# Order of loads in the distance stage: two quarters queued behind the first planes, two parts queued in the second mix

## The diff under test

The loads of quarters 1 and 3 (the 2nd and 4th) used to be queued by GpSimd back to back, right behind the four part stores. Now GpSimd first waits until the planes of group 0 have landed, then queues quarter 1's load, then, after quarter 1 is normalised, its store, and then quarter 3's load. The loads of parts 0 and 1 of quarter 0 are issued by SyncE at the start of the second mix instead of at its end; parts 2 and 3 are loaded where they were. No computation changes.

```diff
@@ SyncE
+                def load_part(j):
+                    sp.dma_start(xs[0].rearrange("p (r a) c -> p r (a c)", a=2)[:, 4 * j:4 * j + 4, :],
+                                 pairs(x1d, 4 * j, 4)).then_inc(S[f"x1_loaded{j}"], 16)
+
                 for hp in range(2):
...
                     load_v()
                     end_phase(sp, QKV0 + 2 * hp)
+                    if hp:
+                        load_part(0)
+                        load_part(1)
                     for j in range(9):
...
                     end_phase(sp, MIX0 + 2 * hp)
-
-                def x1_part(j):
-                    return xs[0].rearrange("p (r a) c -> p r (a c)", a=2)[:, 4 * j:4 * j + 4, :]
-
-                for j in range(4):
-                    sp.dma_start(x1_part(j), pairs(x1d, 4 * j, 4)).then_inc(S[f"x1_loaded{j}"], 16)
+                load_part(2)
+                load_part(3)
@@ GpSimd
                     pool.dma_start(pairs(xnd[PAD:PAD + IMG], 4 * j, 4),
                                    quarter(0)[:, 4 * j:4 * j + 4, :]).then_inc(S[f"part_stored{j}"], 16)
+                pool.wait_ge(S["fk_loaded0"], 48)
                 x1_quarter(1)
+                store_normed(1, 5)
                 x1_quarter(3)
-                store_normed(1, 5)
                 store_base(0)
```

## What the kernel has to compute

```python
# x: (8, 128, 128, 192) f32; _gn is a group norm over 32 groups of 6 channels
x = x + _L0_conv_ref(_gn(x), qkv_w, dw_w, proj_w, temperature)   # qkv, depthwise 3x3, attention, projection
x = x + _L1_conv_ref(_gn(x))

def _L1_conv_ref(feature):            # the array is read as (B=8, 128 channels, 128 rows, 192 columns)
    G, K = 16, 3                      # 16 groups of 8 channels
    ...
    motif = patches...                # 9 shifted windows per channel, 126 x 190 each
    gram = jnp.einsum('bgjcl,bgjdl->bgjcd', motif, motif)
    sq = jnp.einsum('bgjcl,bgjcl->bgjc', motif, motif)
    d2 = sq[..., :, None] + sq[..., None, :] - 2.0 * gram
    nn_idx = jnp.argmin(jnp.where(eye, jnp.inf, d2), axis=-1)
    u_max = jnp.max(nn_idx, axis=-1)
    c_max = jnp.sum(nn_idx == u_max[..., None], axis=-1)
    motif_nn = jnp.take_along_axis(motif, u_max[..., None, None], axis=3)
    term = jnp.floor(motif * motif_nn * c_max[..., None, None] / Cg)
    out_ser = motif * batch_mask + term
    ...                               # folded back: each window is added at its shift
```

## The kernel as it stood

| | |
|---|---|
| time before, median of 3 (lowest, highest) | 17037.91 us (17033.9, 17052.85) |
| the profiled execution's own time | 17018.02 us |
| its span | 17016.3 us |
| mean granted TensorE clock | 0.869 |
| busy: PE / PEld | 14400.4 us (85%) / 9220.7 us (54%) |
| busy: DVE / ACT / POOL | 11031.9 us (65%) / 5596.6 us (33%) / 2622.5 us (15%) |
| DMA, mean over the span | 121 GB/s |
| chain that ended last | PE 60%, DMA 16%, DVE 13%, issue 7%, ACT 1%, POOL 1% |

### Profiler output for the unedited kernel

The page is one execution under the profiler, slowest core; times in us unless marked ns, Lnnn a source line. Parts: engine busy times, 40 slices in busy tenths (PEclk is TensorE's granted clock), DMA queues, the critical chain, the costliest instruction groups (busy, mean ns, idle before and its releaser), DMA issues.

```text
span 17016.3 us, 192403 instructions
## 1 busy us (share of the span) xinstructions
PE 14400.4 (85%) x75496; PEld 9220.7 (54%) x75496; DVE 11031.9 (65%) x18667; ACT 5596.6 (33%) x8880; POOL 2622.5 (15%) x1901
## 2 busy tenths in 40 slices
PE   8878899788997889978889788897888978889788
PEld 3566435664356643566435664356643566445664
DVE  8645876458764587645876458764587745877458
ACT  3323333233332333333333333333333323333333
POOL 0011300113001130011400113001130012300123
PEclk9879998789987899879998789987898878988789
DMA  2256612566125661256622566225662166621665
GB/s 74 71 141 184 152 51 71 144 182 154 50 70 146 180 156 50 68 153 175 154 52 65 159 170 154 53 65 167 165 149 56 62 173 163 147 53 62 177 166 142
DMA packets 1057368, 2054.29 MB, mean 121 GB/s; under 512 B 49186, under 2 KB 796066, under 8 KB 1056420
## 3 DMA queue, kind: packets, MB, share of 16 engines
q1 hardware_dynamic: 891556, 1192.13, 27.8%
q0 software_dynamic: 164864, 849.43, 18.2%
HBM read 1502.39 MB, written 503.32 MB: 118 GB/s over the span
## 4 chain that ended last, share of the span: by engine, by line
PE 60%; DMA 16%; DVE 13%; issue 7%; ACT 1%; POOL 1%; SPq 1%; POOLq 0%; DVEq 0%; ACTq 0%
PE bank L1221 18%; DMA arena<-x_normed,idxr 12%; PE bank L1335 11%; PE bank L1244 7%; PE bank L1285 5%; PE bank L1266 5%; DVE arena L1134 5%; DVE arena L1123 4%; PE bank L1253 4%; DMA arena<-x_normed 2%; PE bank L1315 2%; PE bank L1375 1%; DVE arena L1148 1%; PE bank L1294 1%; PE bank L1297 1%
## 5 line engine op out<-in xcount | busy, mean ns | idle before, releaser
L1375 PE MATMUL bank<-arena,cst 128*128 128x380 f32 x9120 | 3400.9, 519 | 801.1 <-DVE arena L1134 800.9
L930 DVE SCALAR_TENSOR_TENSOR arena<-arena,dwt 128x512 f32<-128x512 f32 x5376 | 3593.8, 746 | 0.0
L1221 PE MATMUL bank<-arena,diag 128*128 128x512 f32 x6912 | 3061.0, 597 | 0.0
L1375 PEld LDWEIGHTS bank<-arena,cst 128*128 128x128 f32 x9120 | 1808.8, 204 | 1978.2 <-DVE arena L1134 920.9
L826 ACT ACTIVATE arena<-arena 128x1520 f32<-128x1520 f32 (+2 forms) x1152 | 1670.7, 1452 | 3454.7 <-DVE arena L1123 3349.1
L1123 DVE SCALAR_TENSOR_TENSOR arena<-arena,small 128x1520 f32<-128x1520 f32 (+2 forms) x1152 | 2009.0, 1775 | 877.3 <-DMA arena<-x_normed,idxr 659.1
L1335 PE MATMUL bank<-arena 126*120 126x216 f32 x9728 | 1923.1, 360 | 622.3 <-ACT arena L801 399.1
L1221 PEld LDWEIGHTS bank<-arena,diag 128*128 128x128 f32 x6912 | 1278.4, 189 | 1776.6 <-issue 1770.1
L1335 PEld LDWEIGHTS bank<-arena 126*120 126x120 f32 x9728 | 1844.7, 191 | 672.3 <-issue 632.4
L640 POOL DMA_INDIRECT arena<-x_normed,idxr x896 | 1583.3, 1767 | 2809.1 <-DVE arena L1123 2700.3
L1134 DVE SCALAR_TENSOR_TENSOR arena<-arena 128x1520 bf16<-128x1520 f32 (+2 forms) x1152 | 1931.9, 1711 | 14.6 <-ACT arena L826 12.2
(11 more groups left out here) (167 smaller groups left out, 11783.2 us busy)
## 6 DMA issues: line engine op xcount, KB each, us to landing
arena<-x_normed SPq DMA_DIRECT2D x384, 756.0 KB
arena<-x_rows SPq DMA_DIRECT2D x160, 768.0 KB, 6.9
v_pieces<-arena SPq DMA_DIRECT2D x128, 768.0 KB, 3.3
arena<-v_pieces SPq DMA_DIRECT2D x192, 512.0 KB, 16.8
arena<-in_x SPq DMA_DIRECT2D x128, 768.0 KB, 5.7
x_rows<-arena SPq DMA_DIRECT2D x128, 768.0 KB, 3.9
x_rows<-arena POOLq DMA_DIRECT2D x32, 3072.0 KB, 14.2
arena<-in_x POOLq DMA_DIRECT2D x32, 3072.0 KB, 14.8
```

Of the source, the lines that this page charges most:

```text
L930: ins = nc.vector.scalar_tensor_tensor(a, tap(t, j), dwt[:, t, j:j + 1], a, ALU.mult, ALU.add)
L1221: last = mm(bank[6 + q % 2][:, :], diag[:, t - 6, j, :], pre[:, t, j // 3:j // 3 + 4, j % 3:j % 3 + 128], start=(j == 0), stop=(j == 8))
L1375: last = mm(dst, wgt, rows(src)[:, a:z, kj:kj + WM], start=False, stop=(k == 8), skip_group_check=True)
```

## Expected

DMA engines were taken to bound the kernel where the change acts: 15 us gained at the first planes less 5 us charged, net 10 us, times 8 images is 80 us, giving 16957 us, range 16890 to 17015.

## Timing with the edit

New time over old: 0.9977, so close to no change.

The changed kernel takes 16994.89 us (median of 20 runs, 16976.09 to 17023.72), the kernel before 17036.82 us (median of its 20 runs on the same chips). The ratio is 0.9977, with a 95% interval of 0.997 to 0.9984: the change takes off 27 to 51 us. One of the 20 runs before took 31075.48 us, where the other 19 lie between 17011.16 and 17057.78 us, and the ratio leaves it out as a slow run. The profiled execution took 16988.75 us, its span is 16987.0 us, 29.3 us under the span before.

A forecast was written before the change was run, and what follows sets the result against it.

The forecast's parts named there:

- The first planes: After each image's second mix, taking 6.3 MB from in front lets ScalarE begin near 5412 instead of 5427.2: 15 us gained.
- The charge for the moved traffic: Quarter 1's store and quarter 3's load run beside the planes of groups 2 and 3: 5 us charged per image.
- The 3 us of slack: Planes of groups 2 and 3 were said to have about 3 us of slack when the moved traffic runs beside them.
- The room was there on the average: Moved bytes were to fall into the later stretch, where the DMA share is only 0.61 to 0.64.
- its way to no gain: Deferred 6.3 MB and normalised store collide with planes of groups 2-4: 17060 us; within 0.2% 0.13, slower by over 0.2% 0.06.
- From group 4 on the lead survives: From group 4's planes on, TensorE with its plane loads paces the stage; net 10 us per image survives to its end.
- released by TensorE's progress: At group 4's 22.4 us wait, contending transfers are released by TensorE's progress, so the wait comes earlier with everything else.
- The two early parts bring nothing: Two parts loaded in the mix gain nothing: VectorE is busy with statistics until 5388.40, starting the first part without a wait.

## Review

### Why the prediction had the direction right and the size wrong

The prediction said 16957 us: 15 us gained an image at the first planes, 5 us charged for traffic moved behind them, 10 us kept to the end, 8 images. The kernel went from 17036.8 to 16994.9 us, ratio 0.9977 (0.997 to 0.9984), a gain of 27 to 51 us and not 80. Per image, in the profiled executions, the lead was 13.4 us at the first planes and 3.8 us at the last. (The planes are three transfers for each of 16 groups of channels; times below are means over the 8 images, counted from the opening of the distance stage, where nothing else is said.)

**The first planes: right.** They wait for transfers that nobody needs yet. With quarter 1 queued behind them, group 0 is reordered 27.4 us after the stage's opening instead of 40.8: 13.4 us where 15 were forecast. The forecast divided 4.6 MB by 310 GB/s; from 11.0 to 27.4 us the changed kernel moved 5.0 MB at 305 GB/s, so this term was not luck. With the wait for them alone taken out again, group 0 fell back to 36.2 us and the kernel to 17037.3 us, ratio 1.0003; with the wait kept and quarter 3's load put back right behind quarter 1's, the kernel took 16989.4 us, ratio 0.9969 (0.9958 to 0.998). Beside this wait, that kernel differs from the one before only in the two parts loaded early, so the wait carries the gain, and carries it alone. The Trainium skill, page "DMA: Bandwidth & Descriptors", section "Issuing engines are not separate DMA queues", says that transfers started by different engines run on the same 16 DMA engines and interleave. This trace agrees: the first planes, issued from SyncE's queue, took 29.8 us beside the loads issued from GpSimd's and 16.5 us without them.

**The charge for the moved traffic: too small, and this is the step that failed.** It was set at 5 us, for groups 2 and 3 alone; what was given back between group 0 and group 15 is 9.6 us. The first loss is at group 3, which came at 93.0 us against 91.8 before: its planes were issued 10.3 us earlier but took 21.9 us instead of 10.4. In the third image the store of normalised quarter 1 and the load of quarter 3, 6.3 MB, are queued together (5415.7 and 5416.9 us) 7 us before its planes are issued, and the chain has a new wait of 20.5 us there. The 3 us of slack that the prediction gave to groups 2 and 3 were there for group 3 only (in the third image of the old trace its reordering ended at 5486.30 and TensorE began it at 5489.40; for group 2 it was 5470.90 and 5471.01), and the old trace had them because these planes met no such traffic. The bytes were the same, only later: over the first 55 us of the stage the changed kernel moves 12.7 MB where the old one moved 17.3 (window rates times length; at most 1.6 MB of the difference are the two parts loaded earlier), the share from 55 to 95 us rises from 0.58 to 0.96, and at 95 us the sums are 24.5 and 25.0 MB. The room was there on the average, as the prediction said, but not at the moment at which the planes of group 3 needed it. With quarter 3's load cut to a sixteenth, they took 11.6 us, group 3 came 11.4 us earlier and group 6 still 8.0, and the kernel took 16968.7 us, ratio 0.996 (0.9945 to 0.9975). The prediction had named this collision as its way to no gain, and held that unlikely.

**"From group 4 on the lead survives": wrong for groups 5 and 6.** Group 4 did come 14.4 us earlier, as its planes wait for TensorE to be done with group 2, which had kept its lead. Group 5's wait for group 3 in the same way (there are two buffers), and group 3 had lost its lead: they were issued at 118.7 us against 119.0, and came 5.6 us earlier only because they took 22.0 us instead of 27.4. Group 6's were issued 12.8 us earlier, but took 31.9 us instead of 22.2, and the lead shrinks to 3.0 us. The prediction held that the transfers beside them are released by TensorE's progress and so come earlier with it. They came less early than the planes: quarter 0's base store by 10.3 us (88.9 us against 99.2), quarter 2's load, which waits for that store to land, by 4.7 (108.0 against 112.7), the load of the next image's first quarter by 7.2 (132.5 against 139.7) and the store of normalised quarter 3 by 2.9 (138.0 against 140.9). So group 6's planes, issued at 137.0 us, now run beside the last two until these land at 149.8 and 158.9 us; before, they were issued at 149.8 us, and the two landed at 154.7 and 163.7. Of the way that quarter 2's load lost, part is that the base store took longer on the full DMA engines (15.5 us against 12.3), part that it was queued 3.6 us after the landing instead of 1.2, behind a longer small addition on GpSimd (3.85 us against 0.84 in the third image). With quarter 2's load cut to a sixteenth, quarter 1's base store landed 9.4 us earlier, the next image's load, which waits for it, at 139.4 us instead of 149.8, and group 6's planes took 20.7 us: it came 11.4 us earlier, with groups 0 to 5 where they were within 0.7 us, and the kernel took 16963.3 us, ratio 0.995 (0.9934 to 0.9967). From group 6 to group 15 the lead is kept (3.0 and 3.8 us), as forecast.

**The two early parts bring nothing: right.** With them put back the kernel took 17006.1 us, ratio 0.998 (0.9971 to 0.999), and every group came within 1 us of its time. VectorE is busy with the statistics until the parts have landed either way.

**Main cause of the measured outcome.** The wait takes 6.3 MB out from in front of the first planes (13.4 us an image). The same bytes come back beside the planes of group 3 and leave the DMA engines full from 55 to 170 us (share 0.93 to 1.01), so that group 3's planes take 11.5 us longer and group 6's 9.7 us longer than before; with the issue times that follow from it, 9.6 of the 13.4 us are gone by group 15. The room lost is from 47 to 55 us, where the changed kernel's DMA engines have a share of 0.15 because quarter 3's load waits in GpSimd's queue for VectorE. With that load put back right behind quarter 1's, it landed at 57.8 us instead of 84.3, and group 15 came 5.5 us earlier still.

**What stays open.** Less arrives in the whole than in the distance stage. With quarter 3's load put back, the whole (16989.4 us) is not told apart from the changed kernel's in spite of those 5.5 us an image; the cut loads of quarters 3 and 2 gave 6.4 and 4.2 us an image at group 15, after 8.0 and 11.4 at group 6. The fold behind the stage took anything from 602 to 619 us for a single image over all profiled executions, so differences of 2 to 3 us an image there cannot be given a cause. A give-back is not excluded: the three executions with the shortest distance stages have the longest folds in the mean (611.6 to 613.3 us, against 608.5 to 610.3 in the other four). Nor was it tried which part of group 6's delay is the next image's load and which the stores of normalised quarters.

### What to carry to other kernels

When a transfer on the critical path shares the DMA engines with bulk that is needed later, let the bulk wait for it; but before counting the gain, look at what will be in flight at the moment at which each later transfer of the path is issued. Room on the average of a stretch is not enough: here the same load cost the planes of one group 10 us when it ran beside them, and the group before it 5 us when it was queued early enough to fill an idle stretch of 8 us. Slack read from the old trace is slack without the moved traffic. With two buffers, what delays one group is met again two groups later. And a transfer chained behind another's landing does not move up with the engine that releases the first, if the DMA engines have become full in between.

### What the runs showed of the hardware

The planes' transfers (756 KB, in rows of 768 bytes) hold SyncE's queue in the issue itself: in the chain of the changed kernel the issues after the first took 3.64, 3.64 and 5.12 us each, where the first took 1.25. 756 KB in 3.64 us are about 210 GB/s, and part stores ran beside them: from the first issue to the landing of group 0 the core moved 305 GB/s at a DMA share of 0.94 (mean over the images), against 333 GB/s at 1.01 with the bulk beside them in the kernel before. So the first planes came earlier because less was moved in front of them, and not at a higher rate. Group 1's came 18.9 us after group 0's (13.8 before), with quarter 1's load beside them (320 GB/s at a share of 1.03 in the third image). Whether the issue or the engines' work sets how long an issue takes was not tried.
